# A two-layer graph kernel: the small bucket goes first, sort columns are mixed, the last table is stored in pieces, and the final rows leave on two queues

## Chip, cores and metric

One NeuronCore of a Trainium2 chip. The metric is the device time of one launch in microseconds (us). TensorE is PE below, VectorE DVE, ScalarE ACT, GpSimd POOL and SyncE SP; "SPq" and the like are the sequencers of the engines, which issue DMAs and wait.

## The reference, cut to what matters

N = 3125 nodes with 256 values each, E = 50000 edges sorted by their target `dst`, 8 edge types. Two layers, each on top of a residual sum:

```python
h = relu(layernorm(x))
for hd in range(4):                       # layer 0: attention, 4 heads of 64
    z = h @ W[hd].T
    e = leaky_relu((z @ a_src)[src] + (z @ a_dst)[dst], 0.01)
    ex = exp(e - segment_max(e, dst)[dst])
    alpha = ex / segment_sum(ex, dst)[dst]
    out[hd] = segment_sum(alpha[:, None] * z[src], dst)
x = x + concat(out)
h = relu(layernorm(x))                    # layer 1: one weight for each edge type
xt = einsum('ni,rio->rno', h, weight)     # 8 tables of 3125 x 256
x = x + relu(segment_sum(xt[etype, dst], src) + bias)
```

Layer 0 gathers by `src` and sums by `dst`; layer 1 gathers by `dst` and type and sums by `src`. The edges come sorted for layer 0; for layer 1 the kernel sorts them by `src` itself.

## The kernel before, in words

Nodes lie in 25 blocks of 128 (`NB`), the last with 53 rows. Edges are cut into 416 tiles of 128 (`NT`). A **bucket** is the tiles whose targets lie in one block: 17 tiles each (`T`), and 8 in the last one (`TL`, `tiles_in`, line 53).

**Stage 1, the layer-0 table (0 to about 64 us).** PE turns h (`turn_h`, L1177) and multiplies it with the weights (`layer0_table`, L1185) block by block, in step with ACT (L1021, L1027, L1034). Ahead of it PE counts edges (L1145), sums the counts (`totals`, L1153) and finds where each tile starts (eight small products, L1236). From these DVE computes the first edges (L651 to L653), and POOL loads slices (L404). Behind L653 DVE goes on with the statistics of blocks 12 to 24 (`bucket_stats`), whose scale (L502, L503) ACT needs for block 12.

**Stage 2, the bucket loop (64 to about 642 us).** For each bucket POOL gathers 17 tiles of rows of `z_table` (L444), one indirect DMA for each tile, into one of two buffers of `G`; it waits until the aggregate of two buckets ago has left the buffer (`s_agg`). DVE does `logits` (L860 to L864), a one-hot of the targets (L716), the turned one-hot of two buckets ahead (L733), the weighted `messages` (L872) and `finish_bucket` (L882 to L890). ACT does the exponentials (`weigh`, L1064, L1065) and the second norm. PE does, in this order: four sort columns, `aggregate` (L1312, 34 matmuls for 17 tiles), `scores` of the next bucket (L1299), `turn_h1` (L1322), the other sort columns (L1218), and `layer1_table` of the bucket before (L1332, 32 matmuls in four chunks of 512 columns). ACT copies each chunk (`copy_xt`, L1092), SP stores the block's 1 MB in one DMA (`store_xt`, L360).

The **sort for layer 1** runs inside this loop. First come 25 rank products (`rank`, L1205 and L1206) with a DVE copy each (L569): 13 ahead of bucket 0, six within each of the aggregates of buckets 0 and 1 (`RANK_CUTS`). Then 400 **columns**: for each, DVE makes two one-hots (L586), ACT a step row (L994) and PE two matmuls (L1218) into two banks. Columns 0 to 207 have 418 wide rows and columns 208 to 399 have 225 (`steps_of`); they go in number order, 17 or 18 a bucket from bucket 2 to bucket 24 (`columns_of`, line 57). At the end PE closes the sums (L1230), and DVE takes them (`take_sums`, L592) and makes the gather indices of the first 224 tiles (`sorted_tiles`).

**Stage 3, layer 1 (642 to about 1165 us).** POOL gathers 406 tiles from `xt_table` (L459) into a ring of 32 slots; ten further tiles are fetched row by row by SP and ACT into `X` (`fetch_rows`, L325). PE sums each tile by a one-hot (`batch`, L1388, two matmul instructions for each tile), DVE adds the result to its block (L954). The late half of the sort is finished beside it (L1129, L939, L1225). PE waits for gathers in groups of four slots.

**Stage 4.** After the last addition DVE applies relu and the residual to five blocks at a time in a loop (L978), and SP stores five blocks at a time, at last the 53 rows of block 24 (L388, L389).

Engines run their instructions in the order written; semaphores alone join them. The buffer, store and wait counts go by the bucket number `b`. The lines that say most about the order on PE in stage 2:

```python
aggregate(b)
if b + 1 < NB:
    scores(b + 1)
if b >= 1:
    turn_h1(b - 1)
if b >= 2:
    for t in range(c0 + 4, c1):
        sort_column(1, 6, t, t % S)
if b >= 1:
    layer1_table(b - 1)
```

## Time and profile before

| what | value |
|---|---|
| median of 3 runs | 1183.24 us (1180.64 to 1185.91) |
| the profiled execution's own time | 1183.75 us |
| its span in the trace | 1181.9 us |
| busy: PE, DVE, ACT, POOL | 78%, 72%, 40%, 67% |
| first and last layer-0 gather | 64.3 us, 593.6 us |
| first layer-1 gather | 643.1 us |

The span is what lies between the first and the last instruction; the time of a run is a little longer. All positions below are microseconds from the start of the span. A row of the order of time gives start, duration, engine, line, operation and tiles, the shapes, how many instructions are merged (x), and in brackets how long the engine was idle before it and what ended that. PE's matmuls are pipelined, so durations of neighbours overlap a little; differences of starts don't. Of TensorE's clock the profile shows the granted share: 1.00 is 2.4 GHz and 0.50 is 1.2 GHz.

### The profile page before, as it was taken

The numbers are of one execution on the slowest core, as the hardware profiler recorded it, in microseconds if no ns is written. First come the engines' busy times: TensorE is split into PE (matmuls) and PEld (weight loads), VectorE is DVE, ScalarE is ACT, GpSimd is POOL, SyncE is SP. The second block draws the span as 40 slices with busy tenths as digits, with TensorE's granted clock in tenths as the row PEclk, the third lists the DMA queues.
The fourth block names the chain that finished last, engine by engine and source line by source line (L and its number), as shares of the span: only waits on it lengthen the run. The fifth ranks groups of instructions, "written<-read, shape, count | busy, mean of one in ns | idle before, by whom it ended". The sixth has DMA issues, their size and how long they took to land.

```text
span 1181.9 us, 21411 instructions
## 1 busy us (share of the span) xinstructions
PE 919.6 (78%) x4573; PEld 674.2 (57%) x4573; DVE 850.6 (72%) x2426; ACT 468.2 (40%) x979; POOL 796.5 (67%) x841
## 2 busy tenths in 40 slices
PE   7975999999999999989995776766765565556552
PEld 6633677777777877777774544544443443334431
DVE  8657688988988899898884778778685444444533
ACT  3800466766767666564674333333320000000000
POOL 2167677777777777777701777777777777777770
PEclk9957899999999999999998888788787778886775
DMA  6464465665655656556522333333333333333355
GB/s 190 138 200 124 122 192 163 189 189 163 202 177 164 214 161 215 165 174 193 146 90 92 108 108 106 109 106 106 109 106 110 107 111 108 110 109 107 111 95 125
DMA packets 63034, 165.88 MB, mean 140 GB/s; under 512 B 16390, under 2 KB 30054, under 8 KB 59688
## 3 DMA queue, kind: packets, MB, share of 16 engines
q0 software_dynamic: 40048, 111.15, 34.2%
q1 hardware_dynamic: 21384, 52.80, 12.8%
q10 hardware_dynamic: 1488, 0.72, 0.3%
q8 instruction: 34, 0.56, 0.2%
q14 instruction: 80, 0.66, 0.2%
HBM read 131.70 MB, written 33.30 MB: 140 GB/s over the span
## 4 chain that ended last, share of the span: by engine, by line
POOL 38%; PE 36%; issue 14%; DMA 5%; DVE 4%; ACT 2%; DVEq 0%; POOLq 0%; ACTq 0%
POOL G L459 27%; PE bank L1312 12%; POOL G L444 11%; PE bank L1332 9%; PE bank L1218 7%; DMA G<-xt_table,idx 4%; PE bank L1388 4%; ACT hn L1021 1%; PE bank L1145 1%; PE bank L1177 1%; DVE scratch L716 1%; PE bank L1185 1%; DVE G L872 1%; DVE Ls L586 1%; DMA G<-z_table,idx 0%
## 5 line engine op out<-in xcount | busy, mean ns | idle before, releaser
L459 POOL DMA_INDIRECT G<-xt_table,idx x406 | 384.7, 948 | 172.2 <-issue 119.4
L444 POOL DMA_INDIRECT G<-z_table,idx x416 | 399.5, 960 | 134.7 <-issue 128.5
L1388 PE MATMUL bank<-G,scratch 128*128 128x256 f32 x812 | 303.3, 502 | 189.4 <-DMA G<-xt_table,idx 182.4
L1388 PEld LDWEIGHTS bank<-G,scratch 128*128 128x128 f32 x812 | 178.0, 247 | 246.9 <-issue 160.5
L954 DVE TENSOR_TENSOR U<-U,bank 128x256 f32 x416 | 173.8, 418 | 196.1 <-PE bank L1388 181.4
L1312 PE MATMUL bank<-G,scratch 128*128 128x260 f32 x832 | 197.6, 395 | 24.7 <-DVE G L872 24.7
L586 DVE TENSOR_SCALAR Ls<-iota,plo,dig 125x128 f16<-125x128 f16 x800 | 187.8, 333 | 30.1 <-PE bank L1218 30.1
L1312 PEld LDWEIGHTS bank<-G,scratch 128*128 128x128 f32 x832 | 159.4, 195 | 54.8 <-issue 29.8
L994 ACT ACTIVATE Hs<-step,nphi 125x418 f16<-125x418 f16 (+1 forms) x400 | 189.6, 554 | 0.0
L1332 PE MATMUL bank<-U,hT 128*128 128x256 f32 x800 | 177.1, 379 | 1.0 <-ACT hT L1085 1.0
L1332 PEld LDWEIGHTS bank<-U,hT 128*128 128x128 f32 x800 | 150.7, 190 | 21.9 <-issue 0.8
L1129 ACT ACTIVATE Hs<-step,nphi 125x193 f16<-125x193 f16 x192 | 87.3, 458 | 146.5 <-PE bank L1225 140.6
L1218 PE MATMUL bank<-Hs,Ls 125*128 125x418 f16 (+1 forms) x800 | 135.9, 300 | 1.7
L716 DVE TENSOR_TENSOR scratch<-bank,lof 128x1024 f32<-128x1024 f32 (+1 forms) x78 | 122.3, 1569 | 5.2 <-issue 5.2
L872 DVE TENSOR_TENSOR G<-G,bank 128x1536 f32<-128x1536 f32 (+3 forms) x75 | 117.9, 1625 | 8.5 <-ACT bank L1064 8.4
L939 DVE TENSOR_SCALAR Ls<-iota,plo,dig 125x128 f16<-125x128 f16 x392 | 109.4, 334 | 4.6 <-ACT U L1124 4.0
L1218 PEld LDWEIGHTS bank<-Hs,Ls 125*128 125x128 f16 x800 | 68.9, 97 | 61.1 <-issue 27.6
L1092 ACT COPY U<-bank 128x512 f32<-128x512 f32 x100 | 55.6, 579 | 91.3 <-PE bank L1332 91.3
L1225 PE MATMUL bank<-Hs,Ls 125*128 125x193 f16 x384 | 75.4, 283 | 0.0
L1225 PEld LDWEIGHTS bank<-Hs,Ls 125*128 125x128 f16 x384 | 44.1, 115 | 41.0 <-issue 16.7
L1085 ACT COPY hT<-bank 128x256 f32<-128x256 f32 x25 | 9.3, 373 | 90.0 <-PE bank L1322 90.0
L1064 ACT ACT_TABLE_LOAD x24 | 30.8, 1283 | 4.0 <-issue 3.6
(220 smaller groups left out, 517.2 us busy)
## 6 DMA issues: line engine op xcount, KB each, us to landing
xt_table<-U SPq DMA_DIRECT2D x25, 1024.0 KB, 5.5
X<-xt_table SPq DMA_DIRECT2D x832, 1.0 KB
rows<-lof_rows SPq DMA_DIRECT2D x22, 544.0 KB
X<-xt_table ACTq DMA_DIRECT2D x448, 1.0 KB
G<-z_table,idx POOLq DMA_INDIRECT x416
G<-xt_table,idx POOLq DMA_INDIRECT x406
z_table<-U SPq DMA_DIRECT2D x25, 132.0 KB, 1.9
xs<-in_x_dram SPq DMA_DIRECT2D x4, 768.0 KB, 10.5
```

Of the source, the lines that this page charges most:

```text
L444: pool.indirect_dma_start(G[:, b % 2 * T + k, :], None, z_table, bass.IndirectOffsetOnAxis(ap=idx0[:, q:q + 1], axis=0),).then_inc(s_g[b % ...
L459: pool.indirect_dma_start(G[:, t % (RB * K), 0:D], None, xt_table, bass.IndirectOffsetOnAxis(ap=idx1[:, t:t + 1], axis=0),).then_inc(s_g1[ ...
L586: V.tensor_scalar(Ls[:, slot, g, :], iota16[0:EP, 0:P], plo[w][:, ds(t, 1)], dig[w][:, g, ds(t, 1)], ALU.is_equal, ALU.mult).then_inc(s_L[ ...
L716: return V.tensor_tensor(into, numbers.rearrange("p (a n) -> p a n", a=1).to_broadcast((P, n, P)), lof[:, ds(t0, n)].rearrange("p (k a) -> ...
L872: V.tensor_tensor(z, z, weights[:, ks, :].rearrange("p k (h a) -> p k h a", a=1).to_broadcast((P, n, H, DH)), ALU.mult).then_inc(s_msg, 1)
L954: V.tensor_tensor(r, r, bank[k % AB][:, 0:D], ALU.add).then_inc(s_acc1, 1)
L994: A.activation(Hs[:, slot, 0:n], step16[0:EP, 0:n], ACT.Sign, bias=nphi[w][:, ds(t, 1)]).then_inc(s_H[w], 1)
L1218: last = T_.matmul(bank[banks + g][:, 0:n], Ls[:, slot, g, :], Hs[:, slot, 0:n], start=False, stop=False)
L1225: last = T_.matmul(bank[6 + g][:, NA + 1:NT + 2], Ls[:, slot, g, :], Hs[:, slot, 0:NT - NA + 1], start=False, stop=False)
L1312: last = T_.matmul(bank[0][:, 0:MW], O[:, at + k, :], G[:, at + k, 0:MW], start=(k == 0), stop=(k == n - 1))
L1332: last = T_.matmul(bank[XB[c % 2]][:, q * D:(q + 1) * D], hT[:, b % 2, j, :], w1s[:, j, 2 * c + q, :], start=(j == 0), stop=(j == 1))
L1388: T_.matmul(bank[k % AB][:, 0:D], O[:, slot, :], messages1, start=True, stop=True).then_inc(s_agg1, 1)
```

## The change

- Buckets are done in the order 24, 0, 1, ..., 23 (`ORDER`). All counts, buffers and waits go by the place `i` in this order, all data by the bucket.
- Columns go in a mixed order (`COLUMN`): wide and narrow ones alternate about evenly. They are spread over the places 2 to 23 (22 places, 18 or 19 a place); the sums are closed at place 23, ahead of a table; DVE takes them and sorts at place 24, ahead of finishing that bucket.
- `RANK_CUTS` is (3, 13, 25): 3 ranks ahead of the first bucket, 10 with it (3 within its aggregate and 7 behind), 12 with the next (7 within and 5 behind).
- The last pass has an order of its own on PE (aggregate, turn, table, turn, table) and on ACT (the exponentials ahead of the copies of table 22).
- The last block of `xt_table` is stored in four pieces, each after its copy.
- In stage 1 the first turn of h goes ahead of `totals`, and the eight products L1236 go behind the second table.
- The last eight gathers signal in pairs on semaphores of their own; the last group of PE's batches is taken out of its loop and waits for these pairs.
- The final sums and stores go in pieces of 2, 3, 4, 4, 4, 4 and 4 blocks (`CHUNKS`), without a loop on DVE, the even pieces and the 53 rows stored by SP, the odd ones by ACT.

The diff, cut to its core (where `b` only became `i` or `ORDER[i]` it is left out):

```diff
-FC = 5
+CHUNKS = (2, 3, 4, 4, 4, 4, 4)
-RANK_CUTS = (13, 19, NB)
+RANK_CUTS = (3, 13, NB)
...
-def columns_of(b):
-    return (0, 0) if b < 2 else ((b - 2) * EC // (NB - 2), (b - 1) * EC // (NB - 2))
+ORDER = [NB - 1] + list(range(NB - 1))
+def columns_of(i):
+    return (0, 0) if i < 2 else (min((i - 2) * EC // (NB - 3), EC), min((i - 1) * EC // (NB - 3), EC))
+def column_order():
+    whole, part = iter(range(EC - LATE)), iter(range(EC - LATE, EC))
+    return [next(part) if (n + 1) * LATE // EC > n * LATE // EC else next(whole) for n in range(EC)]
+COLUMN = column_order()
...
+        last_gathers = [s_g1[-2], s_g1[-2], s_g1[-1], s_g1[-1], s_g[0], s_g[1], s_g[1]]
+        groups, fetched_groups = NT // GROUP, len(ALONE + BOTH)
+        pairs = (16 * (4 * (groups - 1) + 2), 16 * (4 * (groups - 1) - (fetched_groups - 1) + 2))
+        last_landed = [pairs[0], pairs[0], pairs[1], pairs[1], landed(NB - 1) + 16, landed(NB - 2) + 32, landed(NB - 2) + 32]
...
+        def store_out(eng, c):
+            at = chunks()[c]
+            eng.wait_ge(s_fin, c + 1)
+            z = min(at.stop, NB - 1)
+            eng.dma_start(out[at.start * P:z * P, :].rearrange("(b p) d -> p b d", p=P), xs[:, at.start:z, :]).then_inc(s_out, 16)
+            if at.stop == NB:
+                eng.dma_start(out[full:N, :], xs[0:rest, NB - 1, :]).then_inc(s_out, 16)
...
 # SP
-            for b in range(NB - 4, NB):
-                store_xt(b)
-            sp.wait_ge(s_xtout[0], 16 * (NB // 2 + 1))
+            for i in range(NB - 4, NB - 1):
+                store_xt(i)
+            for c in range(4):
+                sp.wait_ge(s_xtc, 4 * (NB - 1) + c + 1)
+                sp.dma_start(xt_v[ORDER[-1] * P:(ORDER[-1] + 1) * P, c * 512:(c + 1) * 512],
+                             stage[:, (NB - 1) % 2, c * 512:(c + 1) * 512]).then_inc(s_xtout[(NB - 1) % 2], 16)
+            sp.wait_ge(s_xtout[0], 16 * (NB // 2 + 4))
...
-            for c in range(NB // FC):
-                sp.wait_ge(s_fin, c + 1)
-                n = min(FC, NB - 1 - c * FC)
-                sp.dma_start(out_v[:, c * FC:c * FC + n, :], xs[:, c * FC:c * FC + n, :]).then_inc(s_out, 16)
-            sp.dma_start(out[full:N, :], xs[0:rest, NB - 1, :]).then_inc(s_out, 16)
-            sp.wait_ge(s_out, 16 * (NB // FC + 1))
+            for c in range(0, len(CHUNKS), 2):
+                store_out(sp, c)
+            sp.wait_ge(s_out, 16 * (len(CHUNKS) + 1))
...
 # POOL
-            for b in range(NB):
+            for i, b in enumerate(ORDER):
...
-                ).then_inc(s_g1[t % (RB * K) // 4], 16)
+                ).then_inc(s_g1[t % (RB * K) // 4] if t < NT - K else last_gathers[t - (NT - K)], 16)
...
 # DVE
+                if i == NB - 1:
+                    dve.wait_ge(s_srt[1], 1)
+                    take_sums(6, slice(0, NT + 2), own)
+                    sorted_tiles(*EARLY, own)
+                    V.sem_inc(s_sorted1[0], 1)
+                finish_bucket(i)
             second_norm(NB - 1)
-            dve.wait_ge(s_srt[1], 1)
-            take_sums(6, slice(0, NT + 2), own)
-            sorted_tiles(*EARLY, own)
-            V.sem_inc(s_sorted1[0], 1)
             row_indices(0)
...
-            with dve.Fori(0, NB // FC) as c:
-                r = acc1[:, ds(c * FC, FC), :]
-                q = xs[:, ds(c * FC, FC), :]
-                V.scalar_tensor_tensor(q, r, 0.0, q, ALU.max, ALU.add).then_inc(s_fin, 1)
+            for at in chunks():
+                V.scalar_tensor_tensor(xs[:, at, :], acc1[:, at, :], 0.0, xs[:, at, :], ALU.max, ALU.add).then_inc(s_fin, 1)
...
 # ACT
+            i = NB - 1
+            weigh(i)
+            copy_xt(i - 2, 0, 4)
+            deviation1(i - 1)
+            next_h(i - 1)
+            copy_hT1(i - 1)
+            copy_xt(i - 1, 0, 2)
+            deviation1(i)
+            copy_xt(i - 1, 2, 4)
+            next_h(i)
+            copy_hT1(i)
+            copy_xt(i, 0, 4)
...
+            for c in range(1, len(CHUNKS), 2):
+                store_out(act, c)
...
 # PE
+            turn_h(0)
             totals(s_cnttc, s_tott)
-            pe.wait_ge(s_over, 1)
-            for c in range(NCH):
-                last = T_.matmul(bank[7][0:TG, 8 + 2 * c:10 + 2 * c], later[:, c * TG:(c + 1) * TG], cntw[:, :], start=True, stop=True)
-            last.then_inc(s_first, 1)
             pe.wait_ge(s_wtc, 1)
-            turn_h(0)
             for b in range(NB):
                 if b + 1 < NB:
                     turn_h(b + 1)
                 layer0_table(b)
+                if b == 1:
+                    pe.wait_ge(s_over, 1)
+                    for c in range(NCH):
+                        last = T_.matmul(bank[7][0:TG, 8 + 2 * c:10 + 2 * c], later[:, c * TG:(c + 1) * TG], cntw[:, :], start=True, stop=True)
+                    last.then_inc(s_first, 1)
...
-            ranks_within = [1, 3, 5, 10, 12, 14]
+            ranks_behind = [[2, 5, 7], [2, 5, 8, 11, 13, 15, 16]] + [[]] * (NB - 2)
...
+                if i >= 2:
+                    columns(n0 + 4, n1)
+                if i == NB - 2:
+                    close_sums(6, s_srt[1])
+                if i == 1:
+                    pe.wait_ge(s_w1, 32)
+                if i >= 1:
+                    layer1_table(i - 1)
+            aggregate(NB - 1, [])
+            turn_h1(NB - 2)
+            layer1_table(NB - 2)
             turn_h1(NB - 1)
             layer1_table(NB - 1)
...
+                    if final and s == RB - 1:
+                        if not fetched:
+                            pe.wait_ge(last_gathers[k], last_landed[k])
...
-            with pe.Fori(0, (NT - LATE) // (RB * K)) as i:
+            with pe.Fori(0, (NT - LATE) // (RB * K) - 1) as i:
                 for s in range(RB):
                     batch(LATE, i, s, False)
+            for s in range(RB):
+                batch(LATE, (NT - LATE) // (RB * K) - 1, s, False, final=True)
```

## Rows read from the trace of the kernel before

**Rows 1.** The page: span, the chain by engine, layer 1's gathers.

```profile
span 1181.9 us, 21411 instructions
...
POOL 38%; PE 36%; issue 14%; DMA 5%; DVE 4%; ACT 2%; DVEq 0%; POOLq 0%; ACTq 0%
...
L459 POOL DMA_INDIRECT G<-xt_table,idx x406 | 384.7, 948 | 172.2 <-issue 119.4
```

**Rows 2.** One line's instructions, layer 0's gathers: durations, first and last start.

```profile
L444 POOL DMA_INDIRECT G<-z_table,idx x416: 942/947/1412, 64.3 to 593.6; - x139
```

**Rows 3.** Waits of POOL: us in total, times, longest.

```profile
POOL G L444 <- PE bank L1312: 6.1, 6, 3.2
```

**Rows 4.** Order of time, stage 1: first products, first turn, the scales.

```profile
18.59 1.54 PE L1236 MATMUL bank<-cntw,srt 25*104 25x2 f32 x8 [0.38 <-DVE over L648]
...
20.06 1.12 PE L1177 MATMUL bank<-ident,hn 128*128 128x128 f32 x4
...
33.36 0.17 DVE L503 SCALAR_TENSOR_TENSOR nmr<-mean,rstd 128x14 f32<-128x14 f32 x1
...
37.06 0.60 ACT L1021 ACTIVATE hn<-xs,nmr,rstd 128x256 f32<-128x256 f32 x1
```

**Rows 5.** Stretches: ranks ahead of bucket 0, then bucket 1's aggregate; PEclk is the clock.

```profile
core 0: us, PE busy (x) PEld busy (x) DVE busy (x) ACT busy (x) POOL busy (x), PEclk, DMA share, GB/s
73.00:86.60 13.60, 13.58 (x27) 4.66 (x28) 7.48 (x13) 0.00 (x0) 10.25 (x12) 0.50 0.86 286
...
116.00:125.00 9.00, 8.86 (x19) 4.97 (x20) 4.54 (x7) 0.60 (x1) 6.85 (x8) 0.50 0.41 107
```

**Rows 6.** Order of time on PE in bucket 1: matmuls, a rank, matmuls.

```profile
116.14 2.07 PE L1312 MATMUL bank<-G,scratch 128*128 128x260 f32 x4 [7.87 <-DVE G L872]
118.01 0.54 PE L1205 MATMUL bank<-U,before_p 125*125 125x400 f16 x1
...
119.00 2.10 PE L1312 MATMUL bank<-G,scratch 128*128 128x260 f32 x4
```

**Rows 7.** Order of time on PE: bucket 10 (wide columns), bucket 17 (narrow).

```profile
309.49 7.07 PE L1332 MATMUL bank<-U,hT 128*128 128x256 f32 x32
...
318.08 7.62 PE L1312 MATMUL bank<-G,scratch 128*128 128x260 f32 x34
...
326.22 4.97 PE L1218 MATMUL bank<-Hs,Ls 125*128 125x418 f16 x26
331.03 1.24 PE L1332 MATMUL bank<-U,hT 128*128 128x256 f32 x5
...
473.66 4.06 PE L1218 MATMUL bank<-Hs,Ls 125*128 125x225 f16 x28
477.56 2.77 PE L1332 MATMUL bank<-U,hT 128*128 128x256 f32 x12
```

**Rows 8.** Order of time on DVE: the logits of bucket 23.

```profile
586.46 0.30 DVE L860 TENSOR_TENSOR lg<-G,bank 128x136 f32<-128x136 f32 x1 [0.95 <-DMA G<-z_table,idx]
```

**Rows 9.** The chain of waits, end of stage 2: start, us, what.

```profile
604.68 3.48 PE bank L1332 x16
...
621.61 6.93 PE bank L1332 x32
...
630.60 7.19 PE bank L1332 x32
...
637.81 0.59 ACT U L1092
...
638.42 3.85 DMA xt_table<-U
```

**Rows 10.** DMA issues of the page: KB each, median us to landing.

```profile
z_table<-U SPq DMA_DIRECT2D x25, 132.0 KB, 1.9
```

**Rows 11.** The chain of waits, the last gathers: start, us, what.

```profile
1146.78 11.36 DMA G<-xt_table,idx
...
1158.36 5.40 PE bank L1388 x12
```

**Rows 12.** Order of time on DVE: the final sums.

```profile
1166.16 7.10 DVE L978 SCALAR_TENSOR_TENSOR xs<-U,xs  x5 [0.64 <-DVE U L954]
```

**Rows 13.** Stretch of the final stores, columns as in rows 5.

```profile
1170.00:1178.00 8.00, 0.00 (x0) 0.00 (x0) 3.26 (x3) 0.00 (x0) 0.00 (x0) 0.50 0.99 337
```

More of the change, by code:

```diff
@@ L46 @@
 MAX_SPREAD = 16.0
-assert EP * EC == E and CH * NCH == EC and E // P + NB <= NT < E // P + NB + 2 * K and NB % FC == 0 and NB % 2 == 1
+assert EP * EC == E and CH * NCH == EC and E // P + NB <= NT < E // P + NB + 2 * K and sum(CHUNKS) == NB and NB % 2 == 1
 assert GROUP == RB * K and LATE // GROUP == min(BOTH) and NT // GROUP == max(BOTH) + 1
@@ L329, in build, with chunks @@
         rest = N - full
+        def chunks():
+            ends = list(itertools.accumulate(CHUNKS))
+            return [slice(z - n, z) for n, z in zip(CHUNKS, ends)]
+        def store_out(eng, c):
[5 more added lines that the diff above has]
+                eng.dma_start(out[full:N, :], xs[0:rest, NB - 1, :]).then_inc(s_out, 16)
         @block.sync
@@ L1087, in copy_xt, with steps @@
-            def copy_xt(b, c0, c1):
-                if b >= 2 and c0 == 0:
-                    act.wait_ge(s_xtout[b % 2], 16 * (b // 2))
-                for c in range(c0, c1):
-                    act.wait_ge(s_xt, b * 4 + c + 1)
-                    A.copy(stage[:, b % 2, c * 512:(c + 1) * 512], bank[XB[c % 2]][:, :]).then_inc(s_xtc, 1)
+            def steps(n0, n1):
+                for n in range(n0, n1):
+                    tile_step(1, COLUMN[n], n % S, n - S + 1 if n >= S else None)
```

290 lines of the change are left out of this document (144 added, 146 removed).

## The prediction

> **What bounds the kernel now.** I read the chain of waits first: POOL carries 38% of it and PE 36% [rows 1]. POOL issues one indirect gather per 128-edge tile, 416 in layer 0 and 406 in layer 1. The layer-1 gathers cost 0.948 us plus about 0.30 us of issue each [rows 1]; 406 x 1.25 = 508 us is a block that nothing in this change shortens. The layer-0 gathers start at 64.3 us and the last one starts at 593.6 [rows 2]; in between POOL waited only 6.1 us for PE, and some 4.3 of that is lost, since each of the six waits holds the usual 0.3 us of issue [rows 3]. So the pitch is (593.6 - 64.3 - 4.3) / 415 = 1.265 us a gather, 21.5 us for 17 tiles: the bucket loop already goes at POOL's pace. What POOL doesn't cover is the table stage before 64 us, the stretch from the last layer-0 gather to the first layer-1 gather (about 49 us), and the end after the last gather. That is where I look for time. All sums are made on the profiled execution, 1183.75 us (span 1181.9 and 1.85 around it), which lies 0.5 us above the median of the runs.
>
> **First rows turned ahead of the small products: 0.2 us.** The eight products of line 1236 take 1.5 us in front of the first turn of h, which starts at 20.06 [rows 4]. Now the turn goes first, but the products stand behind the second table, in a loop where PE and ACT are both full, so what was won at the front is paid two tables later; going through the two orders instruction by instruction leaves 0.2 us. Bounds: 1.5 us, and a loss of 0.5. The loss has a place: DVE waits for these products before its statistics of blocks 12 to 24, so its chain moves by about 2.8 us, from 33.53 (the end of the shift and scale) to 36.3, and ACT wants it for block 12 at 37.06 [rows 4], 36.9 in the new order. POOL's eight slice loads move as much; their users have several microseconds.
>
> **Small bucket first, fewer ranks ahead: 0 in the buckets 0 to 2.** The 416 gathers stay 416, so POOL's sum doesn't change; only its waits can. Gathers of bucket 2 need the aggregate of bucket 0, those of bucket 3 that of bucket 1. The 8-tile bucket is done early (3 rank products ahead of it instead of 13), so the first wait goes. For the second I need TensorE's clock. Rank products ran at 0.50 of it although PE was busy for 13.58 of 13.60 us, and most of bucket 1's aggregate at 0.50 too [rows 5]; that is 1.2 of 2.4 GHz. At this level four matmuls take 1.87 us (0.47 each) and a rank 0.99, after an idle time of 7.87 us [rows 6]; at the upper one 34 matmuls take about 7.5 [rows 7], a rank then about 0.5, an estimate by the same ratio. Bucket 1's last gather starts at 64.1 + 24 x 1.265 = 94.5, its logits 3 us later at the earliest; bucket 0's 16 matmuls and 10 ranks from about 82 on cost 17.4 us at the lower clock, so logits at about 99, the aggregate from 105. It holds 34 matmuls and 7 ranks: 22.9 us all at the lower level, 11.0 at the upper. I take 7 us at the lower level and the rest at the upper, 14.6, close to the 9 us that rows 5 show at 0.50. It ends at 119.8; bucket 2's gathers end at 64.1 + 42 x 1.265 = 117.2: 2.6 us of waiting, and 1.6 more before bucket 4, since five ranks and the place numbers come next. That is 4.2 against 4.3 before. Bounds: a gain of 4.3, a loss of 12 (all at the lower level).
>
> The Trainium skill, "TensorE: Matmul & The Clock Gate", Part 1, says that the slow clock is the default and that sustained matmul activity releases it; by that, the ranks would have the clock up before bucket 1, its aggregate would take 11.0 us and the sum would be 3.6 us lower. I go by rows 5, where ranks alone released nothing.
>
> **Columns mixed, 18.2 a bucket instead of 17.4: 0.** Before, the 208 wide columns came first. A wide bucket's PE turn is 8.14 us (aggregate, scores, turn), 4.81 for 13 columns (0.37 each) and 8.59 for the table and four more: 21.5 us. A narrow column takes 3.90 / 14 = 0.28 [rows 7]. The mixed turn is 8.14 + 18.2 x 0.327 + 6.93 = 21.0, under POOL's 21.5 in every bucket. DVE goes at the wait for the gather as well (0.95 us idle ahead of the logits of bucket 23, [rows 8]). As POOL lost only 4.3 us to PE, the evening out gives nothing by itself; it must only not exceed 21.5. Bounds: 0, and a loss of 22 x 0.45 = 10 us if all columns go at the wide rate.
>
> **A full bucket last, sort sums closed ahead of a table: 11.1 us.** This is the main term. Before, the last bucket had 8 tiles: POOL ended early, but PE went through two full turns behind it. Bucket 23's last gather started about 8 x 1.265 ahead of 593.6, at 583.5; logits 3.0 later [rows 8], the table of 22 at 604.7, of 23 at 621.6, of 24 at 630.6, the last copy ended at 638.4 [rows 9]. New: the last gather starts at 593.4, now of a 17-tile bucket; the bucket before it at 571.9. The table of 22 comes 604.7 - 583.5 = 21.2 later, plus 1.9 for a full one-hot, one more column and the closing of the sums: 595.0, ending at 601.9. The last bucket's logits are at 596.4, its exponentials at 598.3 and the first messages at 600, so the aggregate goes from 601.9 to 609.4; turning and copying 0.9; the table of 23 at 610.3; from there to the last copy 638.4 - 621.6 = 16.8, so 627.1. 11.3 earlier, 0.2 of it already counted. Two new waits stand here. ACT's exponentials come ahead of the copies of table 22, so PE can do two of its four chunks and needs the first copy at 598.5, the second at 600.2: copies fit (0.6 us each). DVE takes the sort sums ahead of finishing the last bucket, 4.4 us after its messages at 603.2: done before 609.4. If neither fits, 4 us come back. What is late next is PE's last two tables, back to back.
>
> **Last table stored in four pieces: 1.6 us.** 1024 KB took 3.85 us behind the last copy [rows 9]; 256 KB lie near the 132 KB stores with 1.9 us [rows 10], so 2.2. Bounds 0 and 1.95. SP's row fetches wait behind these, as before.
>
> **Last batch waits by pairs: 1.5 us.** PE waited for four gathers, the last of which landed 11.36 us after its issue, and then ran seven tiles in a row, about 0.85 us each [rows 11]. With pairs two tiles go ahead. Bounds 0 and 3.4.
>
> **Stores on two queues: 1.1 us.** Stores begin when the first sum is done: 5 buckets, 1.42 us [rows 12], now 2 buckets, 0.57, and no loop to enter. The transfers run at 337 GB/s with DMA engines 0.99 busy [rows 13], so a second queue adds no rate and the gain is the earlier start. Bounds 0 and 1.5.
>
> **Sum:** 0.2 + 0 + 0 + 11.1 + 1.6 + 1.5 + 1.1 = 15.5; 1183.75 - 15.5 = **1168.3**.
>
> **Rivals.** (a) The clock goes up early and buckets 0 to 2 cost POOL nothing: 1164. Rows 5 speak against it; that a smaller share of rank products stands between the matmuls speaks for it. Chance 0.10, with the page's rule above in it. (b) The columns' turn stays above POOL's pace, or the last bucket's two new waits don't fit: 4 to 10 us come back, about 1175. Chance 0.12; for it speaks the slack of only 0.5 us. (c) Bucket 1's aggregate stays at the lower clock: 8.3 us more, 1176.6; chance 0.10, since PE idles before it as it did before. (d) Slower: the lower clock lasts through bucket 2. Then its aggregate costs another 8.5 us and the rest of its turn some 4 to 6 that POOL must wait for: about 1190. It decides from 15.5 us of POOL waits ahead of bucket 5 on; before, the clock was up by 126 us. Chance 0.06. (e) The change doesn't shorten the end, as the second queue shares the busy DMA engines: 1.1 less, inside my range.
>
> **Numbers.** The forecast has 0.62. A measurement of this kernel tells about 0.5%, 5.9 us, from no change. Faster by more: the forecast, (a), nearly all of (b), half of (c): 0.86; within: 0.08; slower: 0.06. The range goes from (a) with an early start, 1163, to (c) with a little more, 1178.
>
> **What would show it.** Right: first layer-0 gather within 0.5 us of 64.1; POOL's waits for PE in layer 0 still 4 to 7 us in all; last layer-0 gather at 593 to 595, and the last copy of the table some 34 us behind it instead of 45; first layer-1 gather near 630; PE going on by pairs in the last batch. Wrong: POOL waits of over 10 us before 150, a POOL pitch over 21.6 us a bucket after that, or a gap on PE between the last aggregate and the last tables.

## The result, and the profile after

The changed kernel takes 1171.43 us (median of 5 runs, 1170.66 to 1174.52) beside 1181.02 us for the kernel before (median of 5 runs). The ratio is 0.9906 with a 95% interval of 0.9888 to 0.9924: 0.9% faster, over the 0.5% that a measurement of this kernel tells from no change. The forecast was 1168.3 with a range of 1163 to 1178. The quotient of the two medians alone is 0.9919, 9.6 us. The forecast was made on one profiled execution, 1183.75 us, which lies 2.7 us above that median; between the two profiled executions the span went from 1181.9 to 1169.4, so there 12.5 us were won where 15.5 were forecast. Cut at five marks, the two traces say where:

| stretch, us | before | after | won | forecast |
|---|---|---|---|---|
| start to the first layer-0 gather | 64.28 | 63.49 | 0.8 | 0.2 |
| first to last start of a layer-0 gather | 529.35 | 532.58 | -3.2 | 0 |
| last such start to the end of the last table copy | 44.77 | 35.08 | 9.7 | 11.1 |
| last copy to the first layer-1 gather | 4.66 | 2.89 | 1.8 | 1.6 |
| first layer-1 gather to the last addition | 522.47 | 520.34 | 2.1 | 1.5 |
| last addition to the end of the span | 16.38 | 15.02 | 1.4 | 1.1 |

(Rounded to tenths, the column sums to 12.6; the span says 12.5.)

The page of the changed kernel, its span, chain by engine and layer-1 gathers [rows 1]:

```profile
span 1169.4 us, 21371 instructions
...
POOL 54%; issue 19%; PE 13%; DMA 5%; DVE 4%; SPq 3%; ACT 2%; DVEq 0%; POOLq 0%; ACTq 0%
...
L491 POOL DMA_INDIRECT G<-xt_table,idx x406 | 384.2, 946 | 160.5 <-issue 118.9
```

The chain is now POOL's for more than half. Most of that shift lies in the buckets with wide columns: from 64 to 300 us the matmuls of the loop (L1312, L1332, L1218) carried 73% of the chain before, where TensorE's turn and POOL's were both 21.5 us, and POOL's gathers carry 53% of it now. It shows who sets the pace, not a gain. The layer-1 gathers cost what they did. Layer 0's gathers [rows 2] and what POOL waited for there [rows 3]:

```profile
L476 POOL DMA_INDIRECT G<-z_table,idx x416: 942/946/1432, 63.5 to 596.1; - x139
```

```profile
POOL G L476 <- PE bank L1354: 7.2, 2, 3.7
```

Two waits hold 7.2 us, of which 6.6 are lost (each holds the usual 0.3 of issue); 4.2 were forecast. The pitch is (532.58 - 6.6) / 415 = 1.267 us for 1.265 before, another us over 415 gathers.

The chain of waits at the end of stage 2 [rows 9]; start, us, what:

```profile
594.21 3.64 ACT Hs L1027 x8
...
599.07 6.91 PE bank L1377 x32
605.98 7.45 PE bank L1354 x34
...
614.11 7.19 PE bank L1377 x32
...
623.35 7.19 PE bank L1377 x32
630.57 0.59 ACT U L1127
631.18 2.08 DMA xt_table<-U
```

This is the order that was forecast: a table, the full aggregate, two tables. It began 4.1 us later than the forecast's 595.0: the gathers came 2.7 us later (596.1 for 593.4), and ScalarE's eight step rows (L1027) set the pace of the last columns in front of it. From 596.5 on TensorE takes 0.90 us for two columns, two step rows of 0.45, and 0.55 just before that.

TensorE in the last batch of layer 1 [rows 11]; the bracket is the idle time before:

```profile
1143.24 1.10 PE L1441 MATMUL bank<-G,scratch 128*128 128x256 f32 x4 [1.64 <-issue]
1148.02 4.09 PE L1441 MATMUL bank<-G,scratch 128*128 128x256 f32 x10 [3.68 <-DMA G<-xt_table,idx]
1153.06 0.67 PE L1441 MATMUL bank<-X,scratch 128*128 128x256 f32 x2 [0.94 <-DMA X<-xt_table]
```

A pair went ahead at 1143.24, five tiles followed at 1148.02, and the last tile waited 0.94 us for rows that SP fetches one by one.

The final sums [rows 12], and then the stretches of the stores [rows 13], columns as in [rows 5]:

```profile
1154.42 7.24 DVE L1011 SCALAR_TENSOR_TENSOR xs<-U,xs 128x512 f32<-128x512 f32 x7
```

```profile
1161.00:1164.00 3.00, 0.00 (x0) 0.00 (x0) 0.65 (x1) 0.00 (x0) 0.00 (x0) 0.50 1.00 339
1164.00:1166.00 2.00, 0.00 (x0) 0.00 (x0) 0.00 (x0) 0.00 (x0) 0.00 (x0) 0.50 0.77 258
1166.00:1168.00 2.00, 0.00 (x0) 0.00 (x0) 0.00 (x0) 0.00 (x0) 0.00 (x0) 0.50 0.06 18
```

The sums begin at once behind the last addition (0.64 us later before). The stores move 339 GB/s with the DMA engines at 1.00, where one queue moved 337 at 0.99. From 1166 on the DMA share is 0.06, one sixteenth, and stays near it for some 3 us: as much as one DMA engine of 16 at work, with the store of the last 53 rows.

### The profile page after: what moved, and what is told of

Same layout as the page of the kernel before. It is cut to its first block, busy times and chain, and to the rows that moved or that the text cites. A ratio compares the mean times of both kernels' runs of the same rounds, so it can differ in the third digit from the quotient of the medians.

```text
span 1169.4 us, 21371 instructions
## 1 busy us (share of the span) xinstructions
PE 911.7 (78%) x4573; PEld 672.1 (57%) x4573; DVE 852.8 (73%) x2428; ACT 467.9 (40%) x979; POOL 797.7 (68%) x841
## 3 DMA queue, kind: packets, MB, share of 16 engines
q1 hardware_dynamic: 20392, 51.65, 12.6%
## 4 chain that ended last, share of the span: by engine, by line
POOL 54%; issue 19%; PE 13%; DMA 5%; DVE 4%; SPq 3%; ACT 2%; DVEq 0%; POOLq 0%; ACTq 0%
POOL G L476 27%; POOL G L491 26%; PE bank L1354 4%; PE bank L1377 3%; DMA G<-xt_table,idx 3%; PE bank L1441 2%; SPq L338 2%; DMA G<-z_table,idx 1%; PE bank L1187 1%; DVE pos L601 1%; ACT Hs L1027 1%; PE bank L1219 1%; ACT hn L1054 1%; SPq L335 1%; DVE xs L1011 1%
## 5 line engine op out<-in xcount | busy, mean ns | idle before, releaser
L1441 PE MATMUL bank<-G,scratch 128*128 128x256 f32 x812 | 306.8, 507 | 182.1 <-DMA G<-xt_table,idx 159.9
L1354 PE MATMUL bank<-G,scratch 128*128 128x260 f32 x832 | 193.9, 391 | 20.3 <-DVE G L904 20.0
L1027 ACT ACTIVATE Hs<-step,nphi 125x418 f16<-125x418 f16 (+1 forms) x400 | 189.3, 554 | 0.0
L1377 PE MATMUL bank<-U,hT 128*128 128x256 f32 x800 | 179.7, 384 | 1.5 <-ACT hT L1120 1.5
L1260 PE MATMUL bank<-Hs,Ls 125*128 125x418 f16 (+1 forms) x800 | 131.4, 301 | 9.1 <-ACT Hs L1027 7.6
```

The costliest lines, as they stand in the source:

```text
L1027: A.activation(Hs[:, slot, 0:n], step16[0:EP, 0:n], ACT.Sign, bias=nphi[w][:, ds(t, 1)]).then_inc(s_H[w], 1)
L1260: last = T_.matmul(bank[banks + g][:, 0:n], Ls[:, slot, g, :], Hs[:, slot, 0:n], start=False, stop=False)
L1354: last = T_.matmul(bank[0][:, 0:MW], O[:, at + k, :], G[:, at + k, 0:MW], start=(k == 0), stop=(k == n - 1))
L1377: last = T_.matmul(bank[XB[c % 2]][:, q * D:(q + 1) * D], hT[:, i % 2, j, :], w1s[:, j, 2 * c + q, :], start=(j == 0), stop=(j == 1))
L1441: T_.matmul(bank[k % AB][:, 0:D], O[:, slot, :], messages1, start=True, stop=True).then_inc(s_agg1, 1)
```

## The experiments

Twelve kernels, in three sets and a single one, each set beside its own runs of the kernel before. Ratios are to those; the unedited changed kernel had 0.9906 and, repeated, 0.9905. The intervals are 0.1 to 0.3% wide on each side, 1 to 3.5 us, so smaller differences of ratios are read from the stretches of the profiles, one execution each. Line numbers of a kernel may differ by some from the changed one's.

**1. The old order of the buckets.** Edit:

```diff
-ORDER = [NB - 1] + list(range(NB - 1))
+ORDER = list(range(NB))
```

> One part undone: the buckets are worked in natural order, the 53-row bucket last, and everything else stays as changed. Theory: the order of the buckets is worth little by itself. Bucket 0 now has 13 ranks and 128 rows again, so the clock's rise and the first logits go as in the kernel before, while at the end of the stage a small place 24 needs only 3 ranks of scores but its tables, copies and pieces cost the same; the last copy ends within 2 us of the changed kernel's 631.2 us and the whole time lies from 3 us under to 3 us over the changed kernel. Rival: the full bucket last is what hides the closing of the sort sums behind the last aggregate; with 6 score tiles there instead of 25 the aggregate is too short, DVE's sums end behind it, and the tail from the last gather to the last copy goes from 35.1 us to 40 us or more, the whole 5 us or more slower.

Measured: 0.9984 (0.9974 to 0.9993); nearly the whole gain is gone. The last gather starts at 597.60, 1.5 us later than in the changed kernel (1.0 of it at the first gather), but the stretch to the last copy takes 45.1 us for 35.1. The chain of waits:

```profile
599.69 7.45 PE bank L1354 x34
...
612.87 6.91 PE bank L1377 x32
...
623.99 7.19 PE bank L1377 x32
...
633.24 8.88 PE bank L1377 x32
```

The theory fell, and the rival's price was right, but not its mechanism. DVE's sums do end behind the short aggregate (at 626.7, the aggregate at 623.3), but DVE is done with the bucket at 629.6, while TensorE is in the table of 23 until 631.2, and its idle time ahead of the last table is the 1.17 us that the changed kernel has too. POOL needs only 10 us for the small bucket (8 x 1.267) behind the full one, and when its last gather starts, at 597.60, TensorE is still ahead of the full bucket's aggregate (599.69), with a whole turn of columns, a table and a short aggregate to do before the last two tables. A short last place ends POOL's work early and nobody else's. (1.7 us of the 45.1 are in the last table, 8.88 us for 7.19; see the end of this document.)

**2. The columns in plain order.** Edit:

```diff
-COLUMN = column_order()
+COLUMN = list(range(EC))
```

> One part undone: the columns of the counting stage are taken in their plain order, the rest stays. Theory: the steady places are bound by POOL's gathers (pitch 1.267 us a gather), so the mixed order is worth little: gather starts stay within 2 us of the changed kernel's last one at 596.0, and the whole time within 2 us of it. Rival: the mix spreads the load between the places, and without it single places run over POOL's pace by 1 us or more each; the last gather starts 5 us or more later and the whole is 5 us or more slower.

Measured: 0.9963 (0.9948 to 0.9978). The rival is right: the last gather starts at 603.78, 7.7 us later. POOL's waits, and then TensorE's turn in a place of wide columns in this kernel and at about the same time in the changed one (the second row of the changed one is cut off by the end of the window):

```profile
POOL G L476 <- PE bank L1354: 18.5, 13, 3.8
```

```profile
284.27 7.07 PE L1377 MATMUL bank<-U,hT 128*128 128x256 f32 x32
291.18 1.85 PE L1260 MATMUL bank<-Hs,Ls 125*128 125x418 f16 x8
292.86 7.62 PE L1354 MATMUL bank<-G,scratch 128*128 128x260 f32 x34
...
301.00 5.51 PE L1260 MATMUL bank<-Hs,Ls 125*128 125x418 f16 x28
306.35 1.89 PE L1377 MATMUL bank<-U,hT 128*128 128x256 f32 x8
```

```profile
285.04 7.62 PE L1354 MATMUL bank<-G,scratch 128*128 128x260 f32 x34
...
306.14 2.14 PE L1354 MATMUL bank<-G,scratch 128*128 128x260 f32 x9
```

From table to table the wide turn takes 306.35 - 284.27 = 22.1 us, without a gap on TensorE; the mixed turn, from aggregate to aggregate, 21.1. POOL's 17 gathers take 21.5. So without the mix the wide places run at TensorE's pace and POOL waits 13 times instead of twice. The narrow places can't give it back, since POOL needs its 21.5 there. (The wide columns fill about half of the places.)

**3. The old last pass, with the small bucket first.** Columns over places 2 to 24, sums closed and taken at the very end:

```diff
-    return (0, 0) if i < 2 else (min((i - 2) * EC // (NB - 3), EC), min((i - 1) * EC // (NB - 3), EC))
+    return (0, 0) if i < 2 else ((i - 2) * EC // (NB - 2), (i - 1) * EC // (NB - 2))
...
-                if i == NB - 2:
-                    close_sums(6, s_srt[1])
...
+            close_sums(6, s_srt[1])
```

> One part undone: the columns run over places 2 to 24 again and the sort sums are closed behind the last table, as in the kernel before, while the small bucket stays first. Theory: what the tail gained (9.7 us from the last gather to the last copy) is mostly this order; 5 to 9 us of it go, the last copy ends at 636 to 640 us instead of 631.2, and the whole is 5 to 9 us slower than the changed kernel. Rival: the tail gained because the last bucket is now full and the gathers end in a different place, so this order alone is worth under 3 us.

Measured: 0.9936 (0.9918 to 0.9954), 3.5 us slower by the difference of the ratios (0.0030 x 1184), a little under the theory's 5 to 9. Last gather to last copy: 38.9 us for 35.1. The chain shows the columns that stand again between the last aggregate and the table of place 23:

```profile
614.31 3.27 ACT Hs L1026 x7
617.72 0.73 PE bank L1254 x4
618.45 6.94 PE bank L1371 x32
```

That table starts at 618.45 for 614.11. The new order of the last pass carries 3.8 us of the tail where the buckets are reordered too; alone (run 1, against the kernel before) it carries nothing, 45.1 for 44.8, or 1.3 us if run 1's slow last table is left out. Reordering alone (run 3 against before) carries 5.9. The two parts need each other.

**4. Four small parts undone.** Products ahead of the first turn, one store for the last table, no pairs, sums and stores in fives on one queue (some 40 lines, as in the kernel before).

> Four small parts undone together, each in a stretch of its own, the bucket loop stays as changed: the products ahead of the first rows' turn, one store of the last table, batches of two steps to the end of layer 1, and final sums and stores in fives on one queue. Theory, by stretch of the profile: first gather about 0.6 us later (63.5 to 64.1), the last copy to the first layer-1 gather 1.8 us longer (2.9 to 4.7), the last gather to the last sum 1.1 us longer, the last sum to the end 1.4 us longer (15.0 to 16.4); in all 4 to 5.5 us slower than the changed kernel. Rival, for the end: the two queues add nothing since the DMA engines are full with one, and the last sum to the end grows by under 0.5 us; rival for the pairs: the end of layer 1 is set by the row fetches, and the last gather to the last sum grows by under 0.5 us.

Measured: 0.9924 (0.9907 to 0.9941). By stretch: first gather 64.26; last copy to first layer-1 gather 4.66 for 2.89 (the pieces carry 1.8, as expected); last layer-1 gather to last addition 14.20 for 13.64 (the pairs carry about 0.6 here; before and after differ by 1.35, and the eleven other kernels with pairs spread from 12.6 to 13.7, so their worth is some 0.6 to 1.4); last addition to end 16.49 for 15.02 (1.5). The stretches add up to 4.6 us, as the theory has it, but by the ratios the whole is only 2.1 us slower (0.0018 x 1184), about half, and the two intervals overlap. The stretches say where the time lies; that the four parts together are worth over 4 us is not shown.

**5. The changed kernel once more,** unedited.

> The changed kernel itself, unedited, beside the runs of the kernel before on one chip, as the measure for the other runs. Theory: its ratio to the kernel before stays within 0.989 to 0.992, and its first gather lies at 64.2 to 64.5 us, as in the runs that kept the new order of the start (64.2 to 64.5), so that the start is worth nothing (64.3 before). Rival: the first gather lies at 63.5 again, and the new order of the start is worth 0.8 us.

Measured: 0.9905 (0.9877 to 0.9933). First gather at 63.97, between the two: the kernels with the new start have 63.20 to 64.52 (runs 1, 2, 3, 5, 6, 7, 8 and 12), those with the old one 64.26 and 64.28. The difference is 0.3 us on average (the mean of the eight is 63.93), less than their spread of 1.3, so a gain at the start is not shown; most of the first profile's 0.8 is chance.

**6. Six ranks ahead of the small bucket.**

```diff
-RANK_CUTS = (3, 13, NB)
+RANK_CUTS = (6, 16, NB)
```

> One size changed: the first of the three rank groups ends at rank 6 instead of rank 3 (cuts 6 and 16 for 3 and 13), so that VectorE counts six ranks ahead of the small bucket's gathers and not three. Theory: the three ranks more fit into VectorE's idle time while it waits for the small bucket's last gather (3.5 us idle there), and the queue of 5 or more ranks behind the second aggregate shortens, so that the first full-clock stretch is reached sooner: POOL's second wait for PE gets about 2 us shorter and the last layer-0 gather starts 1.5 to 2.5 us earlier; the whole about 2 us faster than the changed kernel. Rival: the ranks only move ahead of the first logits and push them back by what they cost (3 x 0.7 us); POOL's waits stay the same in sum, and the whole lies within 1 us.

Measured: 0.9905 (0.9877 to 0.9933), no change in time. In the profile the gathers of layer 0 do take 2.4 us less (63.20 to 593.36, 530.2 for 532.6), and the idle time ahead of the first logits falls from 3.48 to 0.56 us. The second wait, the one that the theory named, goes from 3.5 to 1.4 us:

```profile
POOL G L476 <- PE bank L1354: 4.5, 2, 3.1
```

But that execution lost 1.7 us in its last table (8.86 us for 7.17), and the three runs beside it, at 1173.1 to 1173.7, show no gain. The profile is with the theory, the times with the rival; what the edit is worth stays open.

**7. The weights loaded later.** In SP's loop of row loads:

```diff
-                if b == 2:
+                if b == 4:
                     sp.wait_ge(s_sdm, 1)
```

> One transfer moved: the 2 MB load of the second layer's weights is issued when bucket 4's table is stored instead of bucket 2's, all else as changed. Theory: that load runs beside the small bucket's gathers and makes its last one land 6.2 us after its start instead of about 3; moved, the first logits start about 3 us earlier (75.5 to 76.5 instead of 78.8), POOL's waits for PE fall from 7.2 us in sum to 3 to 5, and the whole is 2 to 4 us faster than the changed kernel. Rival: the load lands beside bucket 1's gathers instead and delays their logits by the same, or the first aggregates at the lower clock set the pace; the whole stays within 1 us.

Measured: 0.9887 (0.9858 to 0.9916), median 1170.82 beside 1173.60 for run 5 on the same chip. The theory's numbers came, but for the first logits (76.93, just outside 75.5 to 76.5), and all four runs are faster than all four of run 5. The first logits in VectorE's order of time and the stretch ahead of them, in the changed kernel:

```profile
78.79 0.22 DVE L892 TENSOR_TENSOR lg<-G,bank 128x64 f32<-128x64 f32 x1 [3.48 <-DMA G<-z_table,idx]
```

```profile
74.00:79.00 5.00, 0.99 (x10) 0.47 (x9) 1.08 (x3) 0.00 (x0) 3.78 (x5) 0.50 1.07 370
```

The same two in this run, and POOL's waits:

```profile
76.93 0.22 DVE L892 TENSOR_TENSOR lg<-G,bank 128x64 f32<-128x64 f32 x1 [0.16 <-DMA G<-z_table,idx]
```

```profile
74.00:79.00 5.00, 2.45 (x13) 0.98 (x12) 3.74 (x9) 0.35 (x2) 3.78 (x4) 0.50 0.49 108
```

```profile
POOL G L476 <- PE bank L1354: 4.6, 2, 3.4
```

With the 2 MB in flight the DMA engines are full (1.07, 370 GB/s) and VectorE idles 3.48 us for the small bucket's last gather; without, the gather is there when VectorE comes. From the first to the last layer-0 gather it takes 594.02 - 63.87 = 530.2 us, 2.4 less than the changed kernel. The gain lies in the first wait, 3.7 to 1.2 us; the second stays at 3.4.

**8. The columns one place earlier.**

```diff
-    return (0, 0) if i < 2 else (min((i - 2) * EC // (NB - 3), EC), min((i - 1) * EC // (NB - 3), EC))
+    return (0, 0) if i < 2 else (min((i - 2) * EC // (NB - 4), EC), min((i - 1) * EC // (NB - 4), EC))
...
```

> One size changed: the columns run over places 2 to 22 instead of 2 to 23, so that none is left when the table of place 22 is due. Theory: that table starts about 594.5 instead of 599.1, the last aggregate at about 602.5 instead of 606.0, and the last copy ends 3 to 4 us earlier; the whole is 3 to 4 us faster than the changed kernel. Rival: with one column more in each place the turn of VectorE, ScalarE and TensorE goes over POOL's pace (21.5 us a place), as it does with the plain order of the columns (22.1); the last gather starts 3 us or more later, and nothing is gained or some lost.

Measured: 0.9916 (0.9886 to 0.9946), no gain. Neither side has it whole. POOL holds its pace (last gather at 594.76), against the rival; the table starts 2.2 us earlier (594.5 was expected), but TensorE then stands still within it:

```profile
596.74 3.72 PE L1377 MATMUL bank<-U,hT 128*128 128x256 f32 x16
602.12 3.72 PE L1377 MATMUL bank<-U,hT 128*128 128x256 f32 x16 [1.66 <-ACT U L1127]
605.68 1.70 PE L1354 MATMUL bank<-G,scratch 128*128 128x260 f32 x7
```

Half of the table is done at 600.5, two of its four chunks fill both banks, and ScalarE copies none before it has the last bucket's exponentials. The last aggregate starts at 605.68 for 605.81: the copies behind the exponentials, one of the two new waits that the prediction named, are what is late next. The exponentials in turn wait for the last gather: issued at 594.76, it lands 4.85 us later. So in this run the chain of waits goes back through POOL's gathers, and fewer columns on TensorE can't shorten it.

**9. Two small edits: products behind the first table, the 53 rows as 48 and 5.**

```diff
-                eng.dma_start(out[full:N, :], xs[0:rest, NB - 1, :]).then_inc(s_out, 16)
+                eng.dma_start(out[full:full + 48, :], xs[0:48, NB - 1, :]).then_inc(s_out, 16)
+                eng.dma_start(out[full + 48:N, :], xs[48:rest, NB - 1, :]).then_inc(s_out, 16)
...
-                if b == 1:
+                if b == 0:
                     pe.wait_ge(s_over, 1)
...
```

> Two small edits in stretches of their own. The products of the counting stage are issued behind the first table instead of the second, so that ScalarE's twelfth block doesn't wait for VectorE's scale (1.18 us in the changed kernel); and the last 53 rows are stored as 48 and 5 rows. Theory: 53 rows go as 53 packets on one DMA engine and end 3 us after the other stores, 48 rows spread over all 16 engines; the last sum to the end falls from 15.0 to 12 to 13 us, and the wait of 1.18 us is gone with the first gather up to 1 us earlier; in all 2 to 3.5 us faster than the changed kernel. Rival for the end: the stores fill the DMA engines till about 1166 of 1169.4 anyway, and the split store only ends where the others do, with under 1 us gained; rival for the start: another wait takes its place and the first gather stays at 63.5 to 64.3.

Measured: 0.9886 (0.9855 to 0.9918). The end shortens from 15.0 to 12.6 us, as the theory says. The DMA share stays full and then stops (the last addition is 2.6 us later in this execution than in the changed kernel's first):

```profile
1166.00:1168.00 2.00, 0.00 (x0) 0.00 (x0) 0.00 (x0) 0.00 (x0) 0.00 (x0) 0.50 1.00 343
1168.00:1170.00 2.00, 0.00 (x0) 0.00 (x0) 0.00 (x0) 0.00 (x0) 0.00 (x0) 0.50 0.18 49
```

The Trainium skill, "DMA: Bandwidth & Descriptors", section "Why a DMA increments its semaphore by 16 and not by 1", says that such a transfer is split over the largest number of engines, up to 16, that divides its outer dimension: one engine for 53 rows, 16 for 48. The trace agrees for the 53 rows (0.06 of the engines ahead of the edit); for the 48 it shows that the end is 2.4 us shorter, not how many engines they took.

At the start the rival is right. ScalarE's wait of 1.18 us for its twelfth block is gone, and the first gather is at 64.07 all the same. TensorE's rows, the first tables:

```profile
19.01 2.02 PE L1228 MATMUL bank<-w0T,hT 128*128 128x268 f32 x4
...
22.91 1.99 PE L1228 MATMUL bank<-w0T,hT 128*128 128x268 f32 x4
25.12 1.69 PE L1228 MATMUL bank<-w0T,hT 128*128 128x268 f32 x4
26.86 1.07 PE L1228 MATMUL bank<-w0T,hT 128*128 128x268 f32 x4
```

A table takes 2.0 us until 25 to 26 us and 1.07 from then on; in the changed kernel the quick ones begin at 21 to 22.

**10 and 11. The edits together.** Run 10 has the edits of 7 and 9; run 11 those of 6, 7, 8 and 9.

> The later load of the weights together with both edits of the run before. Theory: the gains lie in different stretches and add up: the last layer-0 gather starts at 592 to 594 us, the end 2 to 3 us shorter; 4.5 to 6.5 us faster than the changed kernel, ratio to the kernel before about 0.985. Rival: the time won before the last layer-0 gather is lost in the tail or in layer 1, which moves by 1 to 2 us from run to run; under 3 us in all.

> The same, and six ranks ahead of the small bucket, and the columns over places 2 to 22. Theory: with the load moved VectorE is idle only 0.16 us ahead of the first logits, so three ranks more now push them back by about 3 us (76.9 to about 80), which the shorter queue of ranks behind the second aggregate (6 for 9) gives back; the columns leave the last table earlier but ScalarE's copies are late; within 1.5 us of the run before. Rival: both edits add what they gained alone in their stretches (2.3 us at the last gather, 1 us in the tail), 2 to 3 us faster than the run before.

Measured: 0.9867 (0.9843 to 0.9892) and 0.9883 (0.9852 to 0.9914). From first to last layer-0 gather both take 531.2 us, 1.1 more than run 7. In run 10 that is the gathers themselves (949 ns in the middle for 946, 1.2 us over all of them); in run 11 it is POOL's waits, 9.4 us in ten pieces, the second of the two long ones again 3.2. So the ranks and the columns add nothing to the later load; run 11's short span (1165.4) comes from a first gather at 62.05. Run 10 is 4.5 us faster than the changed kernel by the ratios (0.0038 x 1182), the theory's lower end; 2.4 of it lie behind the last addition (12.60 us), and the last layer-0 gather, at 595.41, is later than expected. Run 11 is 1.6 us slower than run 10 by the medians: the rival's further gain isn't there.

**12. The later load and the 48 and 5 rows,** with the products where the change put them.

> The later load of the weights and the 53 rows stored as 48 and 5, with the products behind the second table as the change put them. Theory: the first gather follows from when TensorE's instructions of the start go from their slow form (a first-rows table of 4 products in 2.0 us) to their quick one (1.07 us), which came at 21 to 23 us in the runs with the products behind the second table and at 21, 26 and 28 us in those with them behind the first; so nothing is lost by leaving them there, the first gather lies at 63.2 to 64.5, the last layer-0 gather at 592.5 to 594.5, the last sum to the end is 12.6 us, and the ratio to the kernel before is 0.984 to 0.988. Rival: the products behind the first table were worth their 1.2 us of wait, and this kernel is 1 us or more slower than the one with them (ratio 0.9867), at 0.988 or above.

Measured: 0.9854 (0.9837 to 0.9870), median 1166.55, the lowest ratio of all. Its interval lies below the changed kernel's 0.9905 (0.9877 to 0.9933), though only just, and overlaps with run 10's, so the rival's 0.988 isn't there, but which of the two starts is better stays open. First gather 63.73, last layer-0 gather 593.80, the end 12.63, the span 1163.8.

## Why the prediction was right, and where it wasn't

**Right: the main term.** A full bucket last and the sums closed ahead of a table were to win 11.1 us and won 9.7; the mechanism is the one forecast, and runs 1 and 3 show that both of its halves are needed. The term was 1.4 us too large. The mis-sized step is the table of 22, "21.2 later, plus 1.9": the last gather of the place before the last started at 574.81, and the table came at 599.07, 24.3 later and not 23.1. Some 0.8 of these 1.2 us are the last columns, which went at ScalarE's pace (594.21, eight step rows of 0.45 us each) and not at TensorE's: 15 columns took 4.9 us, and at the 0.55 a pair that they began with they would take 4.1. DVE's sort sums did fit: done at 612.9, the aggregate at 613.4.

**Wrong: 0 for the buckets 0 to 2 and the steady loop,** which lost 3.2 us: POOL's two waits cost 6.6 us, where 4.2 were forecast and 4.3 stood before, and the pitch took 1.0. (The prediction counts buckets by their place here, 0 for the small one.)

The first wait was forecast at 2.6 us and took 3.4; 0.5 of the difference is only that the gathers began 0.6 us earlier than its 64.1. The aggregate that ends this wait ended at 119.9, as forecast (119.8), but that was luck: two errors went against each other. One step that failed is "the 8-tile bucket is done early". It leaves out SP's 2 MB load of the weights, which now lies on the way to the first logits, so that TensorE began the small bucket at 84.0 and not at 82. With a full bucket first the load is hidden, and by the bucket's own 17 gathers, not by the ranks: run 1, with three ranks ahead of a full bucket, has its first logits at 87.68, the kernel before, with 13, at 87.62. Run 7 moves the load; the small bucket begins at 82.1 and the first wait loses 0.8 us. Against this stood the ranks, costed at 0.99 us each: from 92 on they took 0.62, since the clock had risen by then.

The second wait was forecast at 1.6 us and took 3.2. The step is "1.6 more before bucket 4, since five ranks and the place numbers come next", a term too small by half. Behind the end of place 1's aggregate VectorE copies six ranks, makes the place numbers and finishes the bucket before it comes to the next logits, 8.8 us in all, and the next aggregate starts 8.2 us behind these:

```profile
120.41 4.13 DVE L601 COPY_PREDICATED pos<-U,bank 125x400 f32<-125x400 uint16 x6 [0.51 <-PE bank L1248]
...
128.68 0.28 DVE L892 TENSOR_TENSOR lg<-G,bank 128x136 f32<-128x136 f32 x1
```

```profile
136.90 7.62 PE L1354 MATMUL bank<-G,scratch 128*128 128x260 f32 x34
```

Run 6 has three ranks fewer there: 6.7 us instead of 8.8, and a wait that loses 1.1 us instead of 3.2. Run 1, with the old order and the same few ranks ahead, has the second wait too (3.4 us), and its layer-0 gathers take 533.1 us, as many as the changed kernel's 532.6. So the second wait comes from the ranks that moved from ahead of the loop to behind the second aggregate, not from the small bucket. Run 7 leaves this wait as it is; its sum, 4.6 - 0.6 = 4.0, is near the forecast's 4.2, but its parts, 0.8 and 3.1, are not the forecast's 2.6 and 1.6.

The clock fell in this stretch too, but in the changed kernel that is not what sets the second wait. The granted clock of the changed kernel, by stretch, columns as in [rows 5]:

```profile
86.00:97.00 11.00, 11.00 (x45) 5.81 (x44) 5.17 (x9) 0.00 (x0) 8.26 (x10) 0.81 0.44 122
97.00:110.00 13.00, 4.13 (x20) 2.57 (x17) 11.89 (x23) 2.53 (x5) 9.95 (x11) 0.50 0.41 109
110.00:124.00 14.00, 14.00 (x67) 8.30 (x67) 6.71 (x12) 0.05 (x1) 7.82 (x10) 0.99 0.31 82
124.00:131.00 7.00, 5.85 (x16) 4.48 (x16) 6.31 (x24) 0.96 (x2) 5.48 (x6) 0.51 0.42 110
```

It rises while TensorE is busy without a gap (86 to 97), is at 0.50, 1.2 GHz, after idle time (4.13 of 13 us busy), rises again in place 1's aggregate, and is at 0.50 once more after the wait for the place numbers. The first layer-1 table, behind that wait, took 9.62 us for some 7.1 later on. But in run 3 the same wait brought no fall, the table took 7.14, and nothing was won: TensorE then stood idle for VectorE's messages, and the aggregate took 9.38 us for 7.62, the fall of the clock (0.50 from 136.4 to 139.8) having moved into it; POOL's second wait was 5.1 us. Run 11 shows the same two rows, 7.14 and 9.38:

```profile
125.09 7.14 PE L1371 MATMUL bank<-U,hT 128*128 128x256 f32 x32 [0.55 <-ACT hT L1119]
...
136.24 9.38 PE L1348 MATMUL bank<-G,scratch 128*128 128x260 f32 x34 [2.39 <-DVE G L904]
```

That aggregate starts 8.1 us behind its logits (128.19), as in the changed kernel. The rule of the Trainium skill, "TensorE: Matmul & The Clock Gate", Part 1, which the prediction weighed, is borne out here in that the clock rose within matmuls and ranks that ran on end. The saving it was given, 3.6 us, did not come: behind 8.87 us of idle time the first six matmuls of place 1's aggregate were at the lower level again (2.94 us), and the aggregate took 13.7 us, nearer to the forecast's 14.6 than to 11.0.

**Right by a bound: the mixed columns.** They were to win nothing and only to stay under POOL's 21.5 us. TensorE's turn was forecast at 21.0 and is 21.1. Run 2 shows the other end: 7.7 us at the last gather with wide columns in half of the places; the prediction's bound, 10 us, was for wide columns in all. So the mix isn't idle: it pays for the place that the columns gave up.

**The small terms.** The start was to win 0.2, and so little can't be told from chance here (0.3 on average, single starts 1.3 apart). The named risk came true (ScalarE waits 1.18 us for its twelfth block), and run 9 shows that removing it wins nothing there. The pieces: 1.6 forecast, 1.8. The pairs: 1.5 forecast, 0.6 to 1.4; the term left out the row fetches for the last tile, which end the chain in this trace and hold the last tile up (by 0.4 to 0.9 us) in six of the twelve traces with pairs. The other 0.8 us of the 2.1 won in this stretch lie ahead of the last gather, where nothing was changed, and are no part of the prediction. The stores: 1.1 forecast, 1.4 to 1.5, and the DMA engines at 0.99 before and 1.00 after show that the second queue gave no rate; another 2.4 us of this stretch lay in the store of the 53 rows, which the prediction left uncosted.

**The sum.** The forecast was 3.0 us too low against the profiled execution (1171.34 us): the buckets (3.2) and the tail (1.4) took it, and the start, the pieces, layer 1 and the stores gave 1.7 back (0.6 + 0.2 + 0.6 + 0.3), of which the 0.6 of the start and most of layer 1's are chance. Of the signs it named as right, the waits (7.2 us for 4 to 7), the first gather (63.49 for 64.1 within 0.5), the last one (596.1 for 593 to 595) and the first layer-1 gather (634.0 for about 630) were missed, by 0.1 to 4 us; the stretch behind the last gather (35.1 for some 34) and the pairs came. None of the signs of being wrong came, but for 0.5 us of idle TensorE between the last aggregate and the tables, which the sum holds as turning and copying.

## What to carry to other kernels

Put the short piece of work where its engine isn't the bound: a short last place ends the gathers early and leaves every other engine with a full turn behind them, and a short first place takes away the cover of whatever load was hidden behind it. Where a change takes work away from a stretch, list the transfers that stood in its shade. Work that is moved from ahead of a loop comes up somewhere else: ask which engine does it there, and what that engine is late for next. And look at the end of a trace for a DMA share of one sixteenth: here the store of 53 rows cost 2.4 us, more than earlier stores on two queues won (1.4).

## What was not expected of the hardware

- Early in a run TensorE's rows take twice their later time (2.02 and 1.07 us for the same four products) while the column of the granted clock shows 1.00. The column is no evidence there: a trace's first record of the clock lies at 21.62 us in the changed kernel, 20.65 in run 6, 26.37 in run 9 and 27.60 in run 10, and the column counts time without a record as 1.00. In all fourteen traces the rows turn quick at that first record. So the early rows look like the lower level, though no record says so. The turning point lies between 20.6 and 27.6 us and differs for the same start of the program too (20.9 in run 11, 26.4 and 27.6 in runs 9 and 10). With the change's start it had come by 24 in each run. What sets the point isn't shown.
- In two of the runs (1 and 6) the granted clock fell in the last table, after 1.2 us of idle time that was there in the others too, and the table took 8.9 us for 7.2. The first layer-1 table has it the other way round: it took 8.8 us or more in the other runs of the small bucket first, and 7.1 in runs 3 and 11, behind about the same wait. The stretch of run 6 that holds the first half of its last table:

```profile
620.70:624.70 4.00, 3.97 (x11) 3.21 (x12) 0.00 (x0) 0.58 (x1) 0.00 (x0) 0.59 0.49 201
```

- With the change's start the first gather lies anywhere between 63.2 and 64.5 us, so a term of under 1 us at the start can't be told from one profile.
